# Second attention of a decoder layer: the output projection as three fp32r products of halves, and the probabilities' division as tensor-tensor operations of VectorE

## The chip, the cores and the metric

The kernel runs on the 8 cores of one Trainium2 chip. Core b computes batch row b; nothing is exchanged between cores. The metric is the device time of the slowest core in microseconds (us). A core has TensorE (PE in the rows; its weight loads are PEld), VectorE (DVE), ScalarE (ACT), GpSimd (POOL) and SyncE (SP, which here only issues transfers), each with an instruction stream of its own; the streams meet at semaphores that the program sets by hand. Matrix products land in PSUM, all other data lie in SBUF.

## The reference

For each batch row x (128 tokens x 512), with an adapter, pages of a key/value cache and a position chosen by small integer inputs:

```
x = x + attn1(x @ adapter.T)                  # 32 heads of 16, causal, 8 key heads
x = x + ffn(attn2(x))
attn2: q, k, v = x @ Wq.T, x @ Wk.T, x @ Wv.T  # 32 query heads of 128, 8 key heads
       q, k = rope(rmsnorm(q)), rope(rmsnorm(k))
       keys, values = 512 cached ones (masked past the length) + 128 new ones
       p = softmax(q . keys / sqrt(128))
       o = p @ values
       return o @ Wo.T                         # 4096 -> 512
ffn:   x @ kernel + bias + two low-rank terms
```

## The kernel before

After the first attention the kernel works through the second one in eight groups, one key head with its four query heads (R2 = 4) each. Everything is fp32. For most products TensorE runs in the fp32r format; for these a tensor is split by hand: the high half is a copy rounded to fp32r, the low half is the tensor minus that copy, again in fp32r; a product a·b then becomes three fp32r products, high·high, high·low and low·high, summed in PSUM. Transposes, and the output projection of the second attention, are plain fp32.

TensorE does for group i, in program order (`middle_group`): scores of the heads 0 and 1 (three products for each half of the 640 keys), the last product P·V of group i−1 (`pv`), scores of the heads 2 and 3, the projection of the queries, keys and values of group i+1 (`proj`, weights `wg_h`, `wg_l`), two transposes of probabilities (`p2T`, four heads each), the transposes of the cached keys (`cached_kT`), the output projection of group i−1 (`wo2`: four fp32 products 128x512, each two rows in the trace), transposes of the queries (`q2T`), and then transposes of probabilities and P·V in turn. `p2T` waits head by head for `dv_norm`.

VectorE takes for each head the masked, scaled scores from PSUM with their maximum (`max2`, L662), and after ScalarE's exponential (`exp2`, L974) the reciprocal of the row's sum and the division (`norm2`, L674: a `tensor_scalar` that multiplies `prob[:, h]` in place by the 128x1 reciprocal in `stats`). Then it multiplies the queries of group i+1 by cosine and sine tables (`rope_q`, L588, L590), and it makes low halves (of transposed probabilities L681, keys L652, queries L636), half of the weights' high halves (L569), the running sum of the projections (L690), and the scaling of the new key by its norm (`scale_k`, L631).

ScalarE makes the other high halves (`PT_h` L982, `QT_h` L947, `V_h` L962, `wg_h` L968), squares and logarithms for the norms, and copies the attention output (`o2_out`, L987).

GpSimd, in its own order: the rotary sums of queries and key (`rope_q` L389, `rope_k` L394), four short Newton steps for the norms (L373 to L384), low halves of the projection weights (`split_weight`, L362, 128x768 each), of V (`split_v`, L399), and near the end of the FFN weight (`kernel_low`, L366).

SyncE issues the loads in order: for each i the projection weight of group i+3 (1.5 MB) and the output weight of group i+1 (1 MB, into one of two buffers `wo2_w`, `wo_w` in the rows).

The rows call the two-bank PSUM tiles `pair` and the one-bank tiles `bank`; `qk` and `qk_sin` are the queries and the key before and during the rotation.

## Time and profile before

| | |
|---|---|
| median of 3 runs | 207.84 us (207.37 to 208.58) |
| profiled execution | 208.1 us |
| span of its slowest core, core 1 | 206.3 us |
| spans of the eight cores | 202.4 to 206.3 us |
| busy on core 1: PE, DVE, ACT, POOL | 194.3, 148.1, 119.3, 102.8 us |
| granted TensorE clock on core 1, mean | 0.983 of full |

The span runs from the first to the last instruction of a core; the execution's own time is a little longer. Busy times are sums over the whole span. Adjacent operations of one engine overlap slightly in the records (a matrix product that lasts 0.39 can be followed by the next after 0.23), so the distance between two starts says what an operation costs its engine.

### The profile page before, as it was taken

How to read it: one execution, taken by the hardware profiler on the slowest of the kernel's cores; microseconds unless marked ns; L12 is line 12 of the kernel's file. 1: busy time of each engine (PE TensorE's matmuls, PEld its weight loads, DVE VectorE, ACT ScalarE, POOL GpSimd, SP SyncE). 2: the span in 40 equal slices, each digit the busy share in tenths (PEclk: the TensorE clock that was granted, in tenths of full speed). 3: DMA queues.
4: the chain of work that ended last, by engine and by line, in shares of the span. 5: the costliest groups of instructions: out<-in, count | busy, mean ns of one | idle time of the engine just before them, and what ended most of it. 6: DMA issues, size and time to landing. Idle time of an engine off the chain costs nothing.

```text
span 206.3 us, 3544 instructions; the slowest of 8 cores (202.4 to 206.3 us)
## 1 busy us (share of the span) xinstructions
PE 194.3 (94%) x1105; PEld 154.2 (75%) x1105; DVE 148.1 (72%) x390; ACT 119.3 (58%) x354; POOL 102.8 (50%) x125
## 2 busy tenths in 40 slices
PE   7669999899787999999999999999999999999994
PEld 6568553497587688688779868877995887777993
DVE  1710699447975969968898799877879987777441
ACT  2220789625158568657856774795577479564500
POOL 4600600372504794697399179539908954670000
PEclk9979999999969999999999999999999999999999
DMA  5699999679999904451623715253200500310001
GB/s 105 181 211 348 311 342 342 211 253 302 306 300 351 319 33 133 173 203 46 262 70 137 250 55 205 91 218 95 108 0 3 203 0 0 130 79 0 3 0 51
DMA packets 6388, 33.19 MB, mean 161 GB/s; under 512 B 1345, under 2 KB 1857, under 8 KB 3810
## 3 DMA queue, kind: packets, MB, share of 16 engines
q1 hardware_dynamic: 4898, 27.72, 40.2%
q0 software_dynamic: 1472, 5.24, 8.4%
q8 instruction: 9, 0.15, 0.3%
q14 instruction: 9, 0.07, 0.1%
HBM read 32.70 MB, written 0.26 MB: 160 GB/s over the span
## 4 chain that ended last, share of the span: by engine, by line
PE 75%; ACT 7%; DVE 5%; issue 5%; DMA 4%; SPq 1%; POOL 1%; DVEq 0%; ACTq 0%; POOLq 0%
PE bank L1413 12%; PE pair L1429 10%; PE bank L1376 6%; ACT p L869 5%; DMA wa<-in_w_qkv 4%; PE pair L1357 4%; PE pair L1361 4%; PE pair L1358 4%; PE pair L1376 3%; PE bank L1285 3%; PE bank L1286 2%; PE bank L1289 2%; PE pair L1457 2%; PE bank L1397 2%; PE pair L1322 2%
## 5 line engine op out<-in xcount | busy, mean ns | idle before, releaser
L362 POOL TENSOR_TENSOR wg_l<-w_raw,wg_h 128x768 fp32r<-128x768 f32 x26 | 47.7, 1866 | 15.7 <-ACT wg_h L968 13.9
L974 ACT ACTIVATE prob<-prob,stats 128x640 f32<-128x640 f32 x32 | 26.6, 832 | 15.7 <-DVE stats L662 15.7
L662 DVE CUSTOM_DVE_ANT_0 prob<-pair,key_mask,stats 128x640 f32<-128x640 f32 x32 | 28.0, 877 | 7.1 <-PE pair L1361 7.1
L389 POOL TENSOR_TENSOR qk<-qk,qk_sin 128x512 f32<-128x512 f32 x7 | 8.9, 1278 | 28.3 <-DVE qk_sin L590 28.2
L1357 PE MATMUL pair<-KT_h,QT_h 128*128 128x320 f32 x64 | 21.3, 332 | 0.5 <-DVE QT_l L641 0.5
L1429 PE MATMUL pair<-wo_w,OT 128*128 128x512 f32 x48 | 21.6, 593 | 0.0
L1361 PE MATMUL pair<-KT_h,QT_l 128*128 128x320 f32 x64 | 20.3, 318 | 0.1
L1358 PE MATMUL pair<-KT_l,QT_h 128*128 128x320 f32 x64 | 20.4, 318 | 0.0
L982 ACT ACTIVATE PT_h<-bank 128x512 fp32r<-128x512 f32 x26 | 15.4, 597 | 5.4 <-PE bank L1376 5.4
L399 POOL TENSOR_TENSOR V_l<-v_raw,V_h 128x512 fp32r<-128x512 f32 x8 | 11.7, 1462 | 13.6 <-ACT V_h L962 13.6
L681 DVE TENSOR_TENSOR PT_l<-bank,PT_h 128x512 fp32r<-128x512 f32 x26 | 17.2, 679 | 1.8 <-ACT PT_h L982 1.8
L674 DVE TENSOR_SCALAR prob<-prob,stats 128x640 f32<-128x640 f32 (+2 forms) x33 | 18.2, 575 | 0.3
L1376 PE MATMUL bank<-consts,prob 128*128 128x128 f32 x104 | 15.4, 273 | 0.1
L1429 PEld LDWEIGHTS pair<-wo_w,OT 128*128 128x128 f32 x48 | 8.7, 190 | 8.6 <-issue 8.6
L1357 PEld LDWEIGHTS pair<-KT_h,QT_h 128*128 128x128 f32 x64 | 12.6, 197 | 2.3 <-DVE QT_l L641 1.0
L1376 PEld LDWEIGHTS bank<-consts,prob 128*128 128x128 f32 x104 | 12.4, 140 | 1.5 <-issue 0.3
L1358 PEld LDWEIGHTS pair<-KT_l,QT_h 128*128 128x128 f32 x64 | 12.6, 197 | 0.8 <-issue 0.2
L869 ACT ACTIVATE p<-p,nm 128x128 f32<-128x128 f32 x32 | 12.3, 388 | 1.0 <-DVE nm L515 0.6
L1361 PEld LDWEIGHTS pair<-KT_h,QT_l 128*128 128x128 f32 x64 | 12.6, 196 | 0.4 <-DVE QT_l L636 0.4
L1413 PE MATMUL bank<-PT_h,V_h 128*128 128x512 f32 x28 | 12.9, 459 | 0.0
L1285 PE MATMUL bank<-wg_h,xT_h 128*128 128x512 f32 x28 | 11.3, 402 | 1.5 <-DVE wg_l L574 1.5
L1413 PE MATMUL bank<-PT_l,V_h 128*128 128x512 f32 x28 | 11.2, 400 | 0.0
(229 smaller groups left out, 505.3 us busy)
## 6 DMA issues: line engine op xcount, KB each, us to landing
w_raw<-in_w_qkv SPq DMA_DIRECT2D x8, 1536.0 KB, 8.0
wo_w<-in_w_o SPq DMA_DIRECT2D x8, 1024.0 KB, 6.0
wa<-in_w_qkv SPq DMA_DIRECT2D x4, 384.0 KB, 8.2
la<-in_lora_a SPq DMA_DIRECT2D x1, 1024.0 KB
wo<-in_w_o SPq DMA_DIRECT2D x1, 1024.0 KB, 20.1
kern<-in_lora_b SPq DMA_DIRECT2D x1, 1024.0 KB
kern<-in_ffn_kernel SPq DMA_DIRECT2D x1, 1024.0 KB
xT<-in_x_t SPq DMA_DIRECT2D x1, 256.0 KB, 3.3
```

The lines of the kernel that those rows point to most:

```text
L362: e.tensor_tensor(lo, raw, f32(hi), ALU.subtract).then_inc(ev("lo_w"), 1)
L662: e.tensor_tensor_reduce(out=prob[:, h, :].rearrange("p (a k) -> p a k", a=2), in0=pair[h % 2][:, :, 0:KEYS // 2], in1=key_mask[:, :].rear ...
L674: e.tensor_scalar(out=prob[:, h, keys], in0=prob[:, h, keys], scalar1=inv2[:, h:h + 1], scalar2=None, op0=ALU.mult).then_inc(ev("dv_norm"), 1)
L869: e.activation(p1[n % 3][:, j, :], p1[n % 3][:, j, :], ACT.Exp, bias=nm1[n % 3][:, j:j + 1], scale=-1.0, accum_out=sum1[:, r, h:h + 1]).th ...
L974: e.activation(prob[:, h, :], prob[:, h, :], ACT.Exp, bias=nm2[:, h:h + 1], scale=-1.0, accum_out=sum2[:, h:h + 1]).then_inc(ev("ac_exp2"), 1)
L1285: e.matmul(b4, xT_h[:, c, :], wg_h[w][:, c, 0:QC], start=(n == 0), stop=False)
L1357: e.matmul(o, QT_h[:, hc], KT_h[:, ks2], start=True, stop=False)
L1358: e.matmul(o, QT_h[:, hc], KT_l[:, ks2], start=False, stop=False)
L1361: last = e.matmul(o, QT_l[:, hc], KT_h[:, ks2], start=False, stop=True)
L1376: last = e.transpose(t[:, P * h:P * (h + 1)], prob[:, h, P * c:P * (c + 1)], ident)
L1413: last = e.matmul(b5, v, p, start=(c == 0 and m == 0), stop=(c == KC - 1 and m == 2))
L1429: last = e.matmul(wo2_bank(i), OT[:, P * h:P * (h + 1)], wo2_w[i % 2][:, h, :], start=(h == 0), stop=(h == R2 - 1))
```

## The change

The output projection of groups 0 to 6 becomes three fp32r products. For this the output weight and the attention output are split: ScalarE makes the high halves of the weight (`wo_h` in the rows, one 128x512 piece per head) and of the output (`OT_h`), GpSimd the weight's low halves (`wo_l`) of the heads 0 to 2, VectorE that of head 3 and the low half of the output (`OT_l`). There is one buffer of the raw weight in place of two, loaded in four pieces as soon as the low half of the former group's piece is made. The scaling of the new key moves from VectorE to ScalarE (but for the first key). The division becomes a `tensor_tensor` multiplication with the reciprocal broadcast along the row. The last group's projection stays fp32.

```diff
-        wo2_w = [sb(f"wo2_w{k}", [P, R2, D]) for k in range(2)]
+        wo2_w = sb("wo2_w", [P, R2, D])
...
-        own_h, own_l = s2("own_h", [P, KC - 3, D], R32), s2("own_l", [P, KC - 3, D], R32)
-        OT = s2("OT", [P, R2 * P])
+        wo2_h = s2("wo2_h", [P, R2, D], R32)
+        wo2_l = s2("wo2_l", [P, R2, D], R32)
+        OT_h, OT_l = s2("OT_h", [P, R2 * P], R32), s2("OT_l", [P, R2 * P], R32)
...
+        POOL_HEADS = range(R2 - 1)
...
         def sync_program(e):
...
+            def load_output_weight(g, h):
+
+                if g > 0:
+                    output_weight_low(e, g - 1, h)
+                e.dma_start(wo2_w[:, h, :], I["w_o2"][g, :, h, :]).then_inc(ev(f"ld_wo2_{h}"), 16)
...
             for i in range(GROUPS):
                 if i + 3 < GROUPS:
                     load_weight(i + 3)
-                if i + 1 < GROUPS:
-                    load_output_weight(i + 1)
+                if i > 0:
+                    for h in (0, 1, 2, 3):
+                        load_output_weight(i, h)
...
         def pool_program(e):
...
+            def split_output_weight(g, h):
+                raw, hi, lo = output_weight_piece(g, h)
+                output_weight_high(e, g, h)
+                since(e, "pe_wo2", g)
+                e.tensor_tensor(lo, raw, f32(hi), ALU.subtract).then_inc(ev("po_wo2l"), 1)
...
                 if 0 < i < GROUPS - 1:
                     split_v(i)
+                    for h in POOL_HEADS:
+                        split_output_weight(i - 1, h)
...
                 elif i + 2 == GROUPS:
                     for c in range(C // 2):
                         kernel_low(c)
+                    for h in POOL_HEADS:
+                        split_output_weight(i, h)
                     split_v(i + 1)
...
         def vector_program(e):
...
+            def o2_low(i):
+                e.wait_ge(ev("ac_o"), i + 1)
+                e.tensor_tensor(OT_l[:, :], b5, f32(OT_h[:, :]), ALU.subtract)\
+                    .then_inc(ev("dv_o"), 1)
...
             def norm2(i, h, keys=slice(0, KEYS)):
                 e.wait_ge(ev("dv_inv2"), R2 * i + h + 1)
-                e.tensor_scalar(out=prob[:, h, keys], in0=prob[:, h, keys], scalar1=inv2[:, h:h + 1], scalar2=None,
-                                op0=ALU.mult).then_inc(ev("dv_norm"), 1)
+                p = prob[:, h, keys]
+                e.tensor_tensor(p, p, inv2[:, h:h + 1].broadcast_to(list(p.shape)), ALU.mult).then_inc(ev("dv_norm"), 1)
...
                 max2(i, 3)
+                if i > 0:
+                    o2_low(i - 1)
                 inverse2(i, 2)
...
                 norm2(i, 3)
+                if i > 0:
+                    split_output_weight(i - 1, R2 - 1)
...
                 accumulate(i - 1)
-                scale_k(i + 1)
...
             def last_group():
                 i = GROUPS - 1
+                split_output_weight(i - 1, R2 - 1)
                 max2(i, 0)
+                o2_low(i - 1)
                 max2(i, 1)
...
         def scalar_program(e):
...
+            def scale_k(i):
+                e.wait_ge(ev("po_rstd"), norm_count(i))
+                e.wait_ge(ev("po_rope_k"), i)
+                k = qk[:, R2, :, :].rearrange("p a d -> p (a d)")
+                e.activation(k, k, ACT.Copy, scale=rstd[:, R2:R2 + 1]).then_inc(ev("ac_k_scale"), 1)
+
+            def split_output_weight(g, h):
+                raw, hi, lo = output_weight_piece(g, h)
+                output_weight_loaded(e, g, h)
+                since(e, "pe_wo2", g)
+                e.activation(hi, raw, ACT.Copy).then_inc(ev("ac_wo2h"), 1)
...
                 split_weight(2, 3)
+                for h in range(R2):
+                    split_output_weight(0, h)
...
+                split_output_weight(i, 0)
+                scale_k(i + 1)
                 q2T_high(i + 1)
                 pT2_high(i, 2)
                 pT2_high(i, 3)
+                split_output_weight(i, 1)
                 pT2_high(i, 4)
                 new_kT_high(i + 1)
...
+                v_high(i + 1)
+                split_output_weight(i, 2)
+                split_output_weight(i, 3)
...
         def tensor_program(e):
...
                     since(e, "ac_o", i - 1)
+                    since(e, "dv_o", i - 1)
...
+            def wo2_high(i, heads):
 
                 e.wait_ge(ev("ac_o"), i + 1)
                 for h in heads:
+                    output_weight_high(e, i, h)
+                    e.matmul(wo2_bank(i), OT_h[:, P * h:P * (h + 1)], wo2_h[:, h, :], start=(h == 0), stop=False)
+
+            def wo2_low(i):
+
+                o = wo2_bank(i)
+                e.wait_ge(ev("dv_o"), i + 1)
+                for h in range(R2):
+                    e.matmul(o, OT_l[:, P * h:P * (h + 1)], wo2_h[:, h, :], start=False, stop=False)
+                for h in range(R2):
+                    output_weight_low(e, i, h)
+                    last = e.matmul(o, OT_h[:, P * h:P * (h + 1)], wo2_l[:, h, :], start=False, stop=(h == R2 - 1))
+                last.then_inc(ev("pe_wo2"), 1)
```

On GpSimd a middle group, from the last Newton step to the rotary sums of the next group, was:

```order
L384 TENSOR_SCALAR stats<-stats 128x4
L362 TENSOR_TENSOR wg_l<-w_raw,wg_h 128x768 x4
L399 TENSOR_TENSOR V_l<-v_raw,V_h 128x512
L389 TENSOR_TENSOR qk<-qk,qk_sin 128x512
L394 TENSOR_TENSOR qk<-qk,qk_sin 128x128
```

and is now, in the changed kernel with its own line numbers:

```order
L404 TENSOR_SCALAR stats<-stats 128x4
L382 TENSOR_TENSOR wg_l<-w_raw,wg_h 128x768 x4
L425 TENSOR_TENSOR V_l<-v_raw,V_h 128x512
L421 TENSOR_TENSOR wo_l<-wo_w,wo_h 128x512 x3
L409 TENSOR_TENSOR qk<-qk,qk_sin 128x512
L414 TENSOR_TENSOR qk<-qk,qk_sin 128x128
```

Three low halves of the output weight of the group before now stand between V's low half and the rotary sums.

On VectorE, from a group's fourth maximum to the rotary products of the queries, there stood:

```order
L662 ISA prob,stats<-pair,key_mask,stats 128x640
L662 ISA stats 128x1
L670 RECIPROCAL stats<-stats 128x1
L674 TENSOR_SCALAR prob<-prob,stats 128x640
L670 RECIPROCAL stats<-stats 128x1
L674 TENSOR_SCALAR prob<-prob,stats 128x640 x2
L588 TENSOR_TENSOR qk<-bank,tabs 128x512
L590 TENSOR_TENSOR qk_sin<-bank,tabs 128x512
```

and there stands now:

```order
L700 ISA prob,stats<-pair,key_mask,stats 128x640
L700 ISA stats 128x1
L690 TENSOR_TENSOR OT_l<-bank,OT_h 128x512
L708 RECIPROCAL stats<-stats 128x1
L713 TENSOR_TENSOR prob<-prob,stats 128x640
L708 RECIPROCAL stats<-stats 128x1
L713 TENSOR_TENSOR prob<-prob,stats 128x640 x2
L686 TENSOR_TENSOR wo_l<-wo_w,wo_h 128x512
L618 TENSOR_TENSOR qk<-bank,tabs 128x512
L620 TENSOR_TENSOR qk_sin<-bank,tabs 128x512
```

The divisions read two SBUF tensors, the low half of the output comes before three of them, and a low half of the output weight comes after the last.

On ScalarE, from the weights' high halves to the end of the group, there stood:

```order
L968 ACTIVATE wg_h<-w_raw 128x768 x2
L947 ACTIVATE QT_h<-pair 128x512
L982 ACTIVATE PT_h<-bank 128x512
L982 ACTIVATE PT_h<-pair 128x512
L982 ACTIVATE PT_h<-bank 128x512
L957 ACTIVATE KT_h<-bank 128x128
L962 ACTIVATE V_h<-v_raw 128x512
```

and there stands now:

```order
L1012 ACTIVATE wg_h<-w_raw 128x768 x2
L1024 ACTIVATE wo_h<-wo_w 128x512
L1018 ACTIVATE qk<-qk,stats 128x128
L991 ACTIVATE QT_h<-pair 128x512
L1040 ACTIVATE PT_h<-bank 128x512
L1040 ACTIVATE PT_h<-pair 128x512
L1024 ACTIVATE wo_h<-wo_w 128x512
L1040 ACTIVATE PT_h<-bank 128x512
L1001 ACTIVATE KT_h<-bank 128x128
L1006 ACTIVATE V_h<-v_raw 128x512
L1024 ACTIVATE wo_h<-wo_w 128x512 x2
```

The key's scaling and one high half now stand ahead of the queries' high half, the other three later.

## Rows read from the trace of the kernel before

**Rows 1.** The cores: span from first to last instruction, and mean granted TensorE clock.

```profile
core 1: 206.3 us, clock 0.983
```

**Rows 2.** One stretch: length; busy PE, PEld, DVE, ACT, POOL; granted clock; DMA share; GB/s.

```profile
109.44:127.27 17.83, 17.83 (x102) 14.58 (x102) 15.52 (x34) 12.05 (x33) 12.26 (x14) 1.00 0.41 149
```

**Rows 3.** Timeline of TensorE: start, length, engine, line, operation, out<-in.

```profile
127.11 0.31 PE L1357 MATMUL pair<-KT_h,QT_h 128*128 128x320 f32 x1
...
135.54 0.60 PE L1376 MATMUL pair<-consts,prob 128*128 128x128 f32 x4
...
136.85 3.60 PE L1429 MATMUL pair<-wo_w,OT 128*128 128x512 f32 x8
140.28 0.60 PE L1302 MATMUL pair<-consts,qk 128*128 128x128 f32 x4
...
141.62 0.39 PE L1413 MATMUL bank<-PT_l,V_h 128*128 128x512 f32 x1
141.85 0.60 PE L1376 MATMUL pair<-consts,prob 128*128 128x128 f32 x4
...
144.94 0.31 PE L1357 MATMUL pair<-KT_h,QT_h 128*128 128x320 f32 x1
```

**Rows 4.** Timeline of VectorE; in brackets idle time before, and what ended it.

```profile
130.27 0.55 DVE L674 TENSOR_SCALAR prob<-prob,stats 128x640 f32<-128x640 f32 x1
130.74 0.88 DVE L662 CUSTOM_DVE_ANT_0 prob<-pair,key_mask,stats 128x640 f32<-128x640 f32 x1
...
133.56 1.00 DVE L674 TENSOR_SCALAR prob<-prob,stats 128x640 f32<-128x640 f32 x2
135.73 0.69 DVE L588 TENSOR_TENSOR qk<-bank,tabs 128x512 f32<-128x512 f32 x1 [1.18 <-issue]
```

**Rows 5.** Timeline of GpSimd.

```profile
119.13 1.27 POOL L389 TENSOR_TENSOR qk<-qk,qk_sin 128x512 f32<-128x512 f32 x1 [4.99 <-DVE qk_sin L590]
...
123.13 7.31 POOL L362 TENSOR_TENSOR wg_l<-w_raw,wg_h 128x768 fp32r<-128x768 f32 x4
130.40 1.57 POOL L399 TENSOR_TENSOR V_l<-v_raw,V_h 128x512 fp32r<-128x512 f32 x1
137.10 1.27 POOL L389 TENSOR_TENSOR qk<-qk,qk_sin 128x512 f32<-128x512 f32 x1 [5.13 <-DVE qk_sin L590]
...
176.13 2.58 POOL L366 TENSOR_TENSOR wg_l<-kern,wg_h 128x512 fp32r<-128x512 f32 x2
```

**Rows 6.** Single lines: ns min/median/max; then one row of VectorE's timeline.

```profile
L631 DVE TENSOR_TENSOR qk<-qk,stats x8: 279/756/1866, 50.7 to 176.8; 128x128 f32<-128x128 f32 x8
L681 DVE TENSOR_TENSOR PT_l<-bank,PT_h x26: 674/678/694, 67.3 to 191.4; 128x512 fp32r<-128x512 f32 x26
L399 POOL TENSOR_TENSOR V_l<-v_raw,V_h x8: 1269/1552/1579, 64.8 to 181.6; 128x512 fp32r<-128x512 f32 x8
123.26 1.87 DVE L631 TENSOR_TENSOR qk<-qk,stats 128x128 f32<-128x128 f32 x1
```

**Rows 7.** Timeline of ScalarE, the high half of V.

```profile
180.87 0.63 ACT L962 ACTIVATE V_h<-v_raw 128x512 fp32r<-128x512 f32 x1 [0.81 <-PE bank L1413]
```

**Rows 8.** Transfers: issues, KB each, median us to landing.

```profile
w_raw<-in_w_qkv SPq DMA_DIRECT2D x8, 1536.0 KB, 8.0
```

**Rows 9.** Group 1: ScalarE's high half of V, VectorE's last two divisions.

```profile
78.17 0.62 ACT L962 ACTIVATE V_h<-v_raw 128x512 fp32r<-128x512 f32 x1
81.24 1.00 DVE L674 TENSOR_SCALAR prob<-prob,stats 128x640 f32<-128x640 f32 x2
```

**Rows 10.** Group 7 on VectorE: its first and second maximum.

```profile
181.69 0.88 DVE L662 CUSTOM_DVE_ANT_0 prob<-pair,key_mask,stats 128x640 f32<-128x640 f32 x1 [0.71 <-PE pair L1361]
183.27 0.88 DVE L662 CUSTOM_DVE_ANT_0 prob<-pair,key_mask,stats 128x640 f32<-128x640 f32 x1 [0.69 <-PE pair L1361]
```

**Rows 11.** Two stretches of 2 us, columns as in rows 2.

```profile
56.00:58.00 2.00, 1.46 (x6) 0.96 (x5) 2.00 (x5) 0.92 (x2) 0.00 (x0) 0.77 1.02 328
58.00:60.00 2.00, 2.00 (x10) 2.00 (x9) 1.36 (x5) 0.92 (x2) 0.00 (x0) 0.50 0.94 340
```

More of the change, by code:

```diff
@@ L254, in weight_piece, with output_weight_piece, output_weight_loaded, output_weight_high @@
             return w_raw[g % 2][:, c, :], wg_h[g % 2][:, c, :], wg_l[g % 2][:, c, :]
-        def output_weight_loaded(e, g):
-            e.wait_ge(ev(f"ld_wo2_{g % 2}"), 16 * (g // 2 + 1))
+        def output_weight_piece(g, h):
+            return wo2_w[:, h, :], wo2_h[:, h, :], wo2_l[:, h, :]
+        POOL_HEADS = range(R2 - 1)
+        def output_weight_loaded(e, g, h):
+            e.wait_ge(ev(f"ld_wo2_{h}"), 16 * (g + 1))
+        def output_weight_high(e, g, h):
+            e.wait_ge(ev("ac_wo2h"), R2 * g + h + 1)
+        def output_weight_low(e, g, h):
+            if h in POOL_HEADS:
+                e.wait_ge(ev("po_wo2l"), len(POOL_HEADS) * g + h + 1)
+            else:
+                e.wait_ge(ev("dv_wo2l"), g + 1)
         def weight_loaded(e, g):
@@ L933, in rstd_guess @@
                 since(e, "po_rstd", norm_count(i - 1) if i else 0)
-                since(e, "dv_k_scale", i)
+                if i == 1:
+                    e.wait_ge(ev("dv_k_scale"), 1)
+                since(e, "ac_k_scale", i - 1)
                 e.activation(rstd[:, cols], ln_ms[:, cols], ACT.Exp, scale=-0.5).then_inc(ev("ac_guess"), 1)
@@ L1328, in new_kT @@
                 e.wait_ge(ev("ac_sq"), 5 * (i + 1))
-                e.wait_ge(ev("dv_k_scale"), i + 1)
+                if i == 0:
+                    e.wait_ge(ev("dv_k_scale"), 1)
+                else:
+                    e.wait_ge(ev("ac_k_scale"), i)
                 e.transpose(b4[:, 0:P], qk[:, R2, :, :].rearrange("p a d -> p (a d)"), ident).then_inc(ev("pe_tkn"), 1)
@@ L1422, in wo2_bank_free @@
                     since(e, "dv_acc", i)
-            def wo2_heads(i, heads):
+            def wo2_high(i, heads):
                 e.wait_ge(ev("ac_o"), i + 1)
-                output_weight_loaded(e, i)
                 for h in heads:
-                    last = e.matmul(wo2_bank(i), OT[:, P * h:P * (h + 1)], wo2_w[i % 2][:, h, :],
-                                    start=(h == 0), stop=(h == R2 - 1))
-                if R2 - 1 in heads:
-                    last.then_inc(ev("pe_wo2"), 1)
+                    output_weight_high(e, i, h)
[5 more added lines that the diff above has]
+                    e.matmul(o, OT_l[:, P * h:P * (h + 1)], wo2_h[:, h, :], start=False, stop=False)
+                for h in range(R2):
+                    output_weight_low(e, i, h)
+                    last = e.matmul(o, OT_h[:, P * h:P * (h + 1)], wo2_l[:, h, :], start=False, stop=(h == R2 - 1))
+                last.then_inc(ev("pe_wo2"), 1)
             def wo2(i):
                 wo2_bank_free(i)
-                wo2_heads(i, range(R2))
+                wo2_high(i, range(R2))
+                wo2_low(i)
             def acc_T():
@@ L1449, in wo2T_last @@
                 i = GROUPS - 1
-                output_weight_loaded(e, i)
+                for h in range(R2):
+                    output_weight_loaded(e, i, h)
                 e.wait_ge(ev("ac_accT"), 1)
@@ L1456, in wo2T_last @@
                             for h in range(R2 // 2 * half, R2 // 2 * (half + 1)):
-                                last = e.matmul(outT_bank(o), wo2_w[i % 2][:, h, P * o:P * (o + 1)],
+                                last = e.matmul(outT_bank(o), wo2_w[:, h, P * o:P * (o + 1)],
                                                 OT_last[:, P * h:P * (h + 1)], start=(h == 0), stop=(h == R2 - 1))
@@ L1550, in last_group @@
                 wo2_bank_free(i - 1)
-                wo2_heads(i - 1, range(2))
+                wo2_high(i - 1, range(R2))
                 scores2(i, 3)
-                wo2_heads(i - 1, range(2, R2))
+                wo2_low(i - 1)
                 for heads in ((0, 1), (2,), (3,)):
```

41 lines of the change are left out of this document (19 added, 22 removed).

## The prediction, as it was made

> **What bounds the kernel now.** Read first the spans of the cores: the profiled execution took 208.1 us, its slowest core's span is 206.3 us [rows 1], so 1.8 us lie around it, and it is 0.26 us above the median of 207.84. Then the table by stretches: from 109.44 to 127.27 us, one group, TensorE is busy for all of 17.83 us at full clock, VectorE for 15.5, GpSimd for 12.3 [rows 2]; three more stretches, from 91.60 to 162.95, are like it. So in the middle groups TensorE alone sets the period. The order inside a group, from its timeline [rows 3]: group 4's scores begin at 127.11 (I call this 0), the transposes of the probabilities at 8.43, the output projection of the group before at 9.74 (3.43 us to the next start), and group 5 begins at 17.83. The transposes need VectorE's four divisions, head by head.
>
> VectorE's timeline beside it [rows 4]: the division of head 0 starts at 3.16, the last of the four ends at 134.56, which is 7.45; the rotary products of the queries follow at 8.62 after 1.18 us of idleness. GpSimd [rows 5]: four low halves of weights end at 3.3, the low half of V at 4.9, and it then idles 5.13 us until VectorE's rotary products let it add them.
>
> **The wait between VectorE and GpSimd.** The rows to look at longest are of operations that read two SBUF tensors. The key's scaling (L631, a product with a broadcast 128x1 factor, all in SBUF) takes 0.28 us at its shortest and 1.87 at its longest; low halves from PSUM (L681), at 0.67 to 0.69 in 26 cases, never vary [rows 6]. At 123.26 the scaling took 1.87, until 125.13, because GpSimd had begun four subtractions of 1.83 at 123.13, the first of which ends near 124.96 [rows 5, 6]. So such an operation of VectorE waits until GpSimd's current one is over (it was let in at 125.13 − 0.28 = 124.85, 0.1 before), and then goes ahead of GpSimd's next, for three of four were still to come. The other way round, the low half of V at 130.40 takes 1.57 instead of the shortest 1.27, with a division at its start, at 130.27 [rows 4 to 6]. The Trainium skill, "SBUF — State Buffer", section "Who interferes with whom", has this as a rule: a VectorE instruction with two SBUF inputs contends with a GpSimd instruction that reads SBUF, and whoever is first keeps the pair for the whole instruction. The trace agrees but for that last 0.1 us; by the rule's letter each of four hand-overs a group would cost that more, some 2.4 us on the sum below.
>
> **The change, part by part.**
>
> TensorE: per group 3.43 us of fp32 products become 12 products 128x512 of halves. Two of these in P·V start 0.23 us apart (141.62, 141.85) [rows 3], so 2.80: a gain of 0.63 per group, 4.4 us for seven groups. That is all the change can give.
>
> VectorE: (a) the division loses its fast form. In the scalar form 128x640 lasts 0.55 and gives way after 0.47. In the tensor-tensor form 128x128 takes 0.28 and 128x512 takes 0.69 [rows 4, 6], so 1.07 ns per column, 0.82 for 640, giving way after 0.74. Bounds: 0.55 (no change) and 0.88, the two-input operation on 128x640 that finds the maximum [rows 4]. I take 0.82, the same form; 1.08 us a group. (b) The low half of the attention output, after the fourth maximum: like an L681, 0.60 to the next. (c) One low half of the output weight, 0.60, between the last division and the rotary products. (d) The key's scaling leaves, 0.28 or up to 1.87 with its wait.
>
> Without any wait for GpSimd, (a) and (b) put the last division's end at 8.6 (part of their 1.68 us falls into waits for ScalarE that were there). Head 3's transpose wants it at 8.43 + 0.33 = 8.76. So VectorE's longer work alone would still be hidden, by 0.2 us; any further delay stands before TensorE.
>
> ScalarE: four high halves, 0.5 each (the like high half of V is 0.63, with 0.81 of idleness ahead) [rows 7], and the scaling, at most as long as the high half; 12 us of a group are busy [rows 2], so 2.3 more fit. The first high half waits until TensorE has read the former group's (15.7 in the layout below), the scaling for GpSimd's Newton steps, and the high halves of queries and probabilities are queued behind it. In the layout below it starts at 17.4, and TensorE's products that need those halves stand at 19.2 or later, so nothing is late; with the old period it would be at 14 and they at 15.7.
>
> Transfers: 1 MB loads become four of 256 KB, issued behind the 1.5 MB weight (8.0 us to landing) [rows 8]. Issued with GpSimd's last weight half, the weight lands about 8 us later and the first piece 1.3 us (a sixth) after it, some 14 into the group; ScalarE asks at about 16. Hidden by 2 us.
>
> GpSimd: three subtractions 128x512, of the form of L366 (two in 2.58) [rows 5], so 1.27 each, 1.25 apart: 3.8 us. By its sum it still fits: 12.3 + 3.8 is 16.1. But they stand behind V's low half and before the rotary sum, which is where VectorE has its divisions, and both read two SBUF tensors.
>
> **The loop.** Let e be the time at which GpSimd's fourth weight half ends. A division takes its turn at each border, as L631 did. It holds GpSimd up by about 0.55: V's low half lost 0.30 to a division of 0.55, of which the first 0.13 lay ahead of it, so I take the new 0.82 less the same 0.25, some 0.55. From e to the end of the last division: division 0 (0.55), V (1.25), three output-weight halves (3.75), divisions 1 and 2 between them (1.10), division 3 after the last (0.82 less 0.1): 7.37. The maxima and (b) run meanwhile: division 1 is ready at e + 3.0, about when the first output-weight half ends, and the sum is the same whichever wins there. Then (c), 0.52, and from the rotary products to GpSimd's sum 1.37 (135.73 to 137.10): 1.89. From that sum to the first weight half 4.00 (119.13 to 123.13), from there to V's low half 7.27, less the 0.1 that the scaling cost: 7.17 [rows 4, 5]. Together **20.4 us a period** in place of 17.83, a loop through GpSimd and VectorE that TensorE can't shorten. TensorE needs, from head 3's transpose to the next group, 144.94 − 135.87 − 0.63 = 8.44 [rows 3]; so the next group begins at e + 15.8, and e settles at 4.6 in a group, beyond 3.16, as assumed.
>
> Group 1: here V's low half waits for ScalarE's half of V (78.17 in the trace), which moves to about 79.1 behind the four new high halves; V's low half then ends near 81.05, when division 1 is ready. Three halves and three divisions end at 86.5 against 82.24 [rows 9], with 0.2 to spare: 4.0 − 0.63 = 3.4. Groups 2 to 6: 5 × (20.4 − 17.83) = 12.9. Group 7: its first maximum (181.69) now stands behind an output-weight half that ScalarE can split only after V's high half (180.87 to 181.5) and one more (0.5 each) [rows 7, 10]: 1.4 late. The next maximum waited 0.69 for TensorE, which takes up part, and the longer divisions add about 0.8: 1.5. Sum: 3.4 + 12.9 + 1.5 = 17.8; 208.1 + 17.8 = 225.9 for an execution like the profiled one, **225.6** at the median. The bounds of the division, 0.55 and 0.88, move it by 4 × 0.27 × 6 down and 4 × 0.06 × 6 up, −6.5 or +1.4.
>
> **Rivals.**
>
> *As intended, TensorE sets the period.* If a division with a broadcast factor didn't wait for GpSimd, the last would end at 8.6, before 8.76, and GpSimd's 16.1 would fit into 17.2. Then −4.4 and, in group 7, +1.1: 204.5, faster. For it: the sums of every engine fit. Against it: L631, the same operands, at 1.87 [rows 6]. It decides below 0.2 + 0.63 = 0.8 us of waiting per group. 10 in 100.
>
> *VectorE keeps the turn.* If, once let in, it runs its queued operations through while GpSimd stands, one wait replaces three: last division at e + 5.2, GpSimd's third half at e + 8.2, period 8.2 + 4.0 + 7.2 = 19.4. Then 3.0 + 5 × 1.6 + 1.5 = 12.5, so 220. For it: no row shows two such operations queued against a waiting GpSimd. 13 in 100.
>
> *Half of the collisions.* If GpSimd comes so late or early that one or two halves fall beside the maxima (which read PSUM and one SBUF tensor, as L681 does): 18.5 to 19.3 a period, 213 to 218. 11 in 100.
>
> *TensorE slows too.* Behind a stretch in which TensorE was busy for 1.46 of 2.00 us, its granted clock stood at 0.50, 1.2 of 2.4 GHz, for all of the next [rows 11]; with 3 us of idleness a group this may come often. But 1.7 us more on TensorE only moves e to 3.0 and the period to 20.5; other waits then add up to 0.5: 226 to 231. It is counted in the forecast.
>
> *No change*: 3 in 100, the first rival with 0.8 us of waiting.
>
> **Numbers.** The forecast has 63 in 100, its own range 219 to 231. Reaching to the half-collision and to the slow clock gives 212 to 232, which leaves out the first rival, no change, and some tails. About half a per cent is what a measurement of this kernel tells from no change. Faster 0.10, same 0.03, slower 0.87.
>
> **What would show it.** Right: divisions of over 1 us in groups 1 to 6, with GpSimd's output-weight halves between them; TensorE idle 2 to 3 us before the transposes of the probabilities; a period of 20 to 21 us; the projection at 2.8. Wrong: divisions of 0.8 each beside running GpSimd work, or a period of 17.2. It would also be wrong if ScalarE waited for the output-weight pieces.

## The result, and the profile after

The changed kernel takes **229.18 us** (median of 4 runs, 227.98 to 230.15) against 207.61 us (206.90 to 208.58) for the kernel before on the same chip: a ratio of 1.103, 95% interval 1.096 to 1.111. The forecast was 225.6 us, range 212 to 232. On the chips used below some cores held a granted clock of 0.81 for some microseconds of a group, and the kernel before had mean granted clocks down to 0.91 there, so runs are compared by the distance between GpSimd's rotary sums of the queries (the **period**) as well as by their time. The period is the mean over the five groups 2 to 6 unless said otherwise; before it is 17.80 us on all cores.

The profiled execution of the changed kernel took 229.66 us. Its slowest core and its fastest:

```profile
core 2: 227.8 us, clock 0.963
core 5: 223.4 us, clock 0.992
```

GpSimd on core 2 from one rotary sum (L409) to the next, where [rows 5] stood before (columns: start, length, engine, line, operation, out<-in, and idle time with what ended it):

```profile
88.51 1.31 POOL L409 TENSOR_TENSOR qk<-qk,qk_sin 128x512 f32<-128x512 f32 x1 [2.56 <-DVE qk_sin L620]
...
92.52 7.29 POOL L382 TENSOR_TENSOR wg_l<-w_raw,wg_h 128x768 fp32r<-128x768 f32 x4
99.76 1.88 POOL L425 TENSOR_TENSOR V_l<-v_raw,V_h 128x512 fp32r<-128x512 f32 x1
101.60 4.93 POOL L421 TENSOR_TENSOR wo_l<-wo_w,wo_h 128x512 fp32r<-128x512 f32 x3
109.09 1.29 POOL L409 TENSOR_TENSOR qk<-qk,qk_sin 128x512 f32<-128x512 f32 x1 [2.56 <-DVE qk_sin L620]
```

and VectorE beside it, where [rows 4] stood:

```profile
98.56 1.93 DVE L713 TENSOR_TENSOR prob<-prob,stats 128x640 f32<-128x640 f32 x1
...
102.08 0.68 DVE L690 TENSOR_TENSOR OT_l<-bank,OT_h 128x512 fp32r<-128x512 f32 x1
...
102.75 0.82 DVE L713 TENSOR_TENSOR prob<-prob,stats 128x640 f32<-128x640 f32 x1
...
103.57 3.64 DVE L713 TENSOR_TENSOR prob<-prob,stats 128x640 f32<-128x640 f32 x2
107.14 0.68 DVE L686 TENSOR_TENSOR wo_l<-wo_w,wo_h 128x512 fp32r<-128x512 f32 x1
107.74 0.68 DVE L618 TENSOR_TENSOR qk<-bank,tabs 128x512 f32<-128x512 f32 x1
```

Read the two together. GpSimd's fourth weight half ends at 99.81 (the forecast's e). The first division was issued at 98.56 and lasts 1.93 instead of 0.82, so it waited until about 99.67. V's low half, started at 99.76, lasts 1.88 instead of 1.27: it stood for the division. The next two divisions take 3.64 for what alone would be 1.56, with two output-weight halves beside them, which in turn stretch from 1.25 to 1.85. The rotary products, and with them GpSimd's sum, come after all of this. GpSimd has no idle time but the 2.56 us before its sum.

TensorE waits where the forecast put it, at the transposes of the probabilities, 2.1 us in this group:

```profile
105.47 0.33 PE L1443 MATMUL bank<-consts,prob 128*128 128x128 f32 x1 [0.67 <-DVE prob L713]
107.27 0.33 PE L1443 MATMUL bank<-consts,prob 128*128 128x128 f32 x1 [1.47 <-DVE prob L713]
107.43 0.60 PE L1443 MATMUL pair<-consts,prob 128*128 128x128 f32 x4
107.87 0.60 PE L1386 MATMUL pair<-consts,k_raw 128*128 128x128 f32 x4
108.23 1.83 PE L1496 MATMUL pair<-wo_h,OT_h 128*128 128x512 f32 x4
109.85 1.91 PE L1503 MATMUL pair<-wo_h,OT_l 128*128 128x512 f32 x4
```

Here four products take 1.6 us, since the granted clock fell behind that idleness, as these stretches of 2 us show (columns as in rows 2):

```profile
104.00:106.00 2.00, 1.13 (x8) 0.70 (x7) 2.00 (x2) 0.87 (x6) 2.00 (x2) 1.00 0.95 401
106.00:108.00 2.00, 0.73 (x7) 0.73 (x8) 2.00 (x3) 0.37 (x1) 0.53 (x1) 1.00 0.69 241
108.00:110.00 2.00, 2.00 (x10) 1.63 (x9) 2.00 (x6) 2.00 (x6) 0.91 (x1) 0.62 0.64 197
110.00:112.00 2.00, 2.00 (x7) 1.54 (x6) 2.00 (x5) 0.76 (x2) 1.68 (x5) 0.52 0.17 54
```

On core 5, whose clock is full in the same group, the projection takes 2.84 us (105.43 to 108.27) where the fp32 one took 3.43 [rows 3]:

```profile
105.43 1.17 PE L1496 MATMUL pair<-wo_h,OT_h 128*128 128x512 f32 x4
106.44 1.08 PE L1503 MATMUL pair<-wo_h,OT_l 128*128 128x512 f32 x4
107.36 1.07 PE L1506 MATMUL pair<-wo_l,OT_h 128*128 128x512 f32 x4
108.27 0.60 PE L1366 MATMUL pair<-consts,qk 128*128 128x128 f32 x4
```

### The profile page after: what moved, and what is told of

Same layout as the page of the kernel before. It is cut to its first block, busy times and chain, and to the rows that moved or that the text cites. A ratio compares the mean times of both kernels' runs of the same rounds, so it can differ in the third digit from the quotient of the medians.

```text
span 227.8 us, 3744 instructions; the slowest of 8 cores (223.4 to 227.8 us)
## 1 busy us (share of the span) xinstructions
PE 199.9 (88%) x1133; PEld 162.2 (71%) x1133; DVE 172.5 (76%) x397; ACT 135.6 (60%) x389; POOL 136.6 (60%) x146
## 4 chain that ended last, share of the span: by engine, by line
PE 48%; DVE 23%; ACT 16%; issue 7%; DMA 4%; POOL 2%; DVEq 0%; ACTq 0%; POOLq 0%
DVE prob L713 12%; PE bank L1480 9%; DVE prob L700 7%; ACT p L911 5%; ACT prob L1030 5%; PE bank L1443 5%; PE pair L1496 3%; PE pair L1503 3%; DMA lw<-in_adapters,rows 3%; PE pair L1506 2%; PE pair L1443 2%; ACT sq_junk L942 2%; PE pair L1214 2%; PE pair L1386 2%; PE pair L1534 2%
## 5 line engine op out<-in xcount | busy, mean ns | idle before, releaser
L382 POOL TENSOR_TENSOR wg_l<-w_raw,wg_h 128x768 fp32r<-128x768 f32 x26 | 47.5, 1857 | 16.9 <-ACT wg_h L1012 15.4
L713 DVE TENSOR_TENSOR prob<-prob,stats 128x640 f32<-128x640 f32 (+2 forms) x33 | 42.8, 1320 | 0.3
L421 POOL TENSOR_TENSOR wo_l<-wo_w,wo_h 128x512 fp32r<-128x512 f32 x21 | 33.5, 1621 | 1.1 <-ACT wo_h L1024 1.1
L1443 PE MATMUL bank<-consts,prob 128*128 128x128 f32 x104 | 17.7, 280 | 7.2 <-DVE prob L713 7.2
L1424 PE MATMUL pair<-KT_h,QT_h 128*128 128x320 f32 x64 | 20.6, 321 | 2.1 <-DVE stats L700 1.6
L719 DVE TENSOR_TENSOR PT_l<-bank,PT_h 128x512 fp32r<-128x512 f32 x26 | 17.2, 681 | 5.0 <-ACT PT_h L1040 5.0
L1024 ACT ACTIVATE wo_h<-wo_w 128x512 fp32r<-128x512 f32 x28 | 16.6, 624 | 7.2 <-PE pair L1506 7.2
L1428 PE MATMUL pair<-KT_h,QT_l 128*128 128x320 f32 x64 | 19.8, 310 | 0.1
L1425 PE MATMUL pair<-KT_l,QT_h 128*128 128x320 f32 x64 | 19.8, 309 | 0.0
L409 POOL TENSOR_TENSOR qk<-qk,qk_sin 128x512 f32<-128x512 f32 x7 | 9.1, 1295 | 17.0 <-DVE qk_sin L620 16.8
L425 POOL TENSOR_TENSOR V_l<-v_raw,V_h 128x512 fp32r<-128x512 f32 x8 | 12.6, 1575 | 10.7 <-ACT V_h L1006 10.7
L1424 PEld LDWEIGHTS pair<-KT_h,QT_h 128*128 128x128 f32 x64 | 12.0, 188 | 4.6 <-DVE stats L700 1.8
L1443 PE MATMUL pair<-consts,prob 128*128 128x128 f32 x56 | 10.0, 280 | 5.4 <-DVE prob L713 5.3
L1480 PE MATMUL bank<-PT_h,V_h 128*128 128x512 f32 x28 | 12.9, 460 | 0.0
L1425 PEld LDWEIGHTS pair<-KT_l,QT_h 128*128 128x128 f32 x64 | 12.0, 188 | 0.6
L1428 PEld LDWEIGHTS pair<-KT_h,QT_l 128*128 128x128 f32 x64 | 12.0, 188 | 0.4 <-DVE QT_l L663 0.4
```

The costliest lines, as they stand in the source:

```text
L382: e.tensor_tensor(lo, raw, f32(hi), ALU.subtract).then_inc(ev("lo_w"), 1)
L421: e.tensor_tensor(lo, raw, f32(hi), ALU.subtract).then_inc(ev("po_wo2l"), 1)
L713: e.tensor_tensor(p, p, inv2[:, h:h + 1].broadcast_to(list(p.shape)), ALU.mult).then_inc(ev("dv_norm"), 1)
L719: e.tensor_tensor(lo, pT2_bank(i, c), f32(hi), ALU.subtract)\
L1424: e.matmul(o, QT_h[:, hc], KT_h[:, ks2], start=True, stop=False)
L1425: e.matmul(o, QT_h[:, hc], KT_l[:, ks2], start=False, stop=False)
```

## The experiments

Theory 1 is the forecast's: a loop through GpSimd's output-weight halves, the divisions and the rotary products sets the period. The kernels of one call shared a chip and the runs of the kernel before on it.

| kernel | us, median (from, to) | before on that chip | period, us |
|---|---|---|---|
| changed, scalar division | 218.84 (218.26, 220.11) | 211.70 (210.95, 213.03) | 19.27 |
| before, tensor division | 214.12 (213.22, 214.69) | 211.70 | 17.82 at full clock |
| divisions on ScalarE | 214.56 (214.14, 215.14) | 211.70 | 18.35 at full clock |
| low halves once | 217.99 (217.34, 218.56) | 211.70 | 18.4 to 18.7 from group 3 on |
| key's scaling on VectorE | 228.41 (227.40, 230.60) | 210.66 (210.17, 212.03) | 20.6 to 20.7 |
| divisions on ScalarE, key later | 214.61 (213.95, 215.17) | 210.66 | 17.5 in group 2, mean 18.0 to 18.15 |
| low halves once, key on VectorE | 217.84 (216.43, 218.22) | 210.66 | 18.4 to 18.8, some 17.67, from group 3 on |
| two heads on GpSimd | 226.72 (225.91, 227.63) | 210.66 | 20.10 |
| changed, again | 228.99 (228.52, 229.51) | 215.14 (214.57, 216.11) | 20.56 to 20.68 |
| group 0 in fp32 | 217.14 (216.45, 218.12) | 215.14 | 17.50 at full clock |
| the same, weight on time | 208.69 (207.41, 209.54) | 207.97 (207.15, 209.42) | 17.50 at full clock |

**The changed kernel with the division in its scalar form.**

```diff
-                e.tensor_tensor(p, p, inv2[:, h:h + 1].broadcast_to(list(p.shape)), ALU.mult).then_inc(ev("dv_norm"), 1)
+                e.tensor_scalar(out=prob[:, h, keys], in0=prob[:, h, keys], scalar1=inv2[:, h:h + 1], scalar2=None,
+                                op0=ALU.mult).then_inc(ev("dv_norm"), 1)
```

> The changed kernel, but the division is again the scalar form (0.55 us long, gives way after 0.47). Theory 1, taking turns: VectorE and GpSimd take turns at the divisions and GpSimd's low halves of the output weight, whichever form the division has, and a period is GpSimd's loop; a shorter division shortens the loop by some 0.27 for each of four, so 19.6 to 19.8 us in place of 20.6, and 222 to 225 us in all. Theory 2, it is the tensor-tensor form that waits: then the scalar form would never be held, the period falls to TensorE's 17.2 and the kernel to 204 to 206. Theory 3, the length of VectorE's operations doesn't matter, only the number of waits: within 1 us of the changed kernel, 228 to 230.

Measured: 19.27 and 218.84, below theory 1's 19.6 to 19.8 and 222 to 225, and far from what the other two theories gave, 204 to 206 and 228 to 230. Part of the time came off outside the periods: group 1 takes 17.2 to 17.6 instead of 18.4 to 18.7, and the stretch behind the last sum 33.8 to 35.3 instead of 34.8 to 36.1. On core 5, VectorE and then GpSimd:

```profile
95.33 1.57 DVE L712 TENSOR_SCALAR prob<-prob,stats 128x640 f32<-128x640 f32 x1
...
99.69 2.97 DVE L712 TENSOR_SCALAR prob<-prob,stats 128x640 f32<-128x640 f32 x2
```

```profile
89.30 7.25 POOL L382 TENSOR_TENSOR wg_l<-w_raw,wg_h 128x768 fp32r<-128x768 f32 x4
96.51 1.55 POOL L425 TENSOR_TENSOR V_l<-v_raw,V_h 128x512 fp32r<-128x512 f32 x1
98.02 4.29 POOL L421 TENSOR_TENSOR wo_l<-wo_w,wo_h 128x512 fp32r<-128x512 f32 x3
```

The scalar form, 0.53 when alone, waits too: 1.57 for one, 2.97 for two. From the fourth weight half's end (96.55) to the last division's (102.66) it is 6.11 us, against 7.40 in the changed kernel (99.81 to 107.21). The difference of 1.29 is that of the periods, 1.3. So the tensor form makes the loop longer, but does not make it: with the projection's halves and the old division the period is still 1.47 above the kernel before.

**The kernel before with the tensor division alone** (the same two lines, the other way round).

> The kernel before with the tensor-tensor division alone; the projection stays fp32. Theory 1, taking turns: GpSimd has no output-weight halves, so only the division of head 0 meets its work; the last division ends near 8.3 in a group, before the 8.76 at which its transpose comes, and the period stays 17.83. Only group 7, where the divisions lie on the path, loses up to 0.8: 207.6 to 208.8. Rival, VectorE's longer divisions are what costs: 4 times 0.27 in each of seven groups, 7.6 us, so 215.

Measured: the period stays at 17.82 on the four cores of the die whose clock was full in the middle groups. On the other die, where stretches of each group stood at 0.81, it is 18.60 with TensorE all but busy throughout; the kernel before has no trace from this chip to set beside it. GpSimd on core 5:

```profile
117.03 1.28 POOL L389 TENSOR_TENSOR qk<-qk,qk_sin 128x512 f32<-128x512 f32 x1 [4.68 <-DVE qk_sin L590]
121.04 7.32 POOL L362 TENSOR_TENSOR wg_l<-w_raw,wg_h 128x768 fp32r<-128x768 f32 x4
128.30 1.90 POOL L399 TENSOR_TENSOR V_l<-v_raw,V_h 128x512 fp32r<-128x512 f32 x1
135.00 1.28 POOL L389 TENSOR_TENSOR qk<-qk,qk_sin 128x512 f32<-128x512 f32 x1 [4.80 <-DVE qk_sin L590]
```

A division holds V's low half up here too (1.90), and the 4.7 us of GpSimd's idleness swallow it. Group 1 is longer, 14.3 to 14.4 instead of 13.5, and so is the stretch behind the last sum, 34.3 instead of 33.6, which theory 1 had expected ("up to 0.8"); the median span of those four cores is 206.1 against 204.6. The time rose by 2.4, where the rival had 7.6. Per middle group the division alone costs nothing at full clock, the projection's halves with the old division 1.47, and both together 2.80: more than the sum of the parts, since a longer division counts inside the loop and not where GpSimd has time left.

**The changed kernel with the divisions of groups 1 to 6 on ScalarE.** VectorE's `norm2` leaves these groups, and ScalarE gets one per head, behind the exponentials:

```diff
+            def norm2(i, h):
+                e.wait_ge(ev("dv_inv2"), R2 * i + h + 1)
+                e.activation(prob[:, h, :], prob[:, h, :], ACT.Copy, scale=inv2[:, h:h + 1]).then_inc(ev("ac_norm"), 1)
```

> The changed kernel, but ScalarE makes the divisions of groups 1 to 6 (a copy with the reciprocal as its scale, about 0.83 us each, three of them behind the fourth exponential). GpSimd's work stays as it is. Theory 1, taking turns: with nothing of VectorE beside GpSimd's output-weight halves the loop opens, and the period falls to between TensorE's 17.2 and ScalarE's own sum, 14.4 of now and 3.0 more, 17.5; with the squares of the norms queued behind the divisions some waits come back, so 17.3 to 18.5 a period, 206 to 213 in all. Rival, GpSimd has simply too much work for a group: its period stays at 20 or more and the kernel above 222. Rival, ScalarE becomes the bound: 18.5 to 19.5, 213 to 219.

Measured: 18.35 on every core of the die at full clock, 2.25 below the changed kernel, with all of GpSimd's output-weight halves still there. So the halves alone are not the cost. The time, 214.56, lies above theory 1's 206 to 213, as group 1 takes 16.6 to 16.9 here too, where the kernel before takes 13.5. But TensorE does not set 18.35 there: on core 5 ScalarE, and then GpSimd, show another loop, which holds the three divisions that the experiment itself put behind the fourth exponential.

```profile
108.03 0.41 ACT L1020 ACTIVATE qk<-qk,stats 128x128 f32<-128x128 f32 x1 [0.76 <-POOL stats L400]
...
117.99 2.26 ACT L1037 ACTIVATE prob<-prob,stats 128x640 f32<-128x640 f32 x3
...
121.15 0.28 ACT L963 ACTIVATE sq_junk<-bank 128x128 f32<-128x128 f32 x1
```

```profile
104.38 1.30 POOL L409 TENSOR_TENSOR qk<-qk,qk_sin 128x512 f32<-128x512 f32 x1 [1.64 <-DVE qk_sin L620]
...
122.72 1.30 POOL L409 TENSOR_TENSOR qk<-qk,qk_sin 128x512 f32<-128x512 f32 x1 [1.61 <-DVE qk_sin L620]
```

The key's scaling, which the change moved to ScalarE, waits for GpSimd's Newton steps (3.65 us after the sum); high halves, exponentials, divisions and squares are queued behind it, the rotary products wait for the squares, and the next sum comes 14.69 after the scaling: 18.34. I call this loop B, and the forecast's loop A.

**Loop B cut: the same kernel, with the scaling later on ScalarE.**

```diff
-                scale_k(i + 1)
                 q2T_high(i + 1)
                 pT2_high(i, 2)
                 pT2_high(i, 3)
+                scale_k(i + 1)
```

> The kernel with the divisions of groups 1 to 6 on ScalarE (period 18.35, of cores at full clock too), and the key's scaling moved on ScalarE behind the high halves of the queries and of two sets of probabilities. Theory 1: that kernel is held by loop B: GpSimd's last Newton step, the scaling that waits for it, and everything ScalarE has queued behind, up to the squares that the rotary products wait for. With the scaling later the wait of 0.8 us is gone and TensorE sets the period: 17.2 to 17.6, so 204 to 208 on a chip whose cores keep their clock. Rival: ScalarE's amount of work holds it (16.8 us busy, with waits that only move): 18.0 or more, 211 or more.

Two periods on core 5 (columns as in rows 2), the first at nearly full clock, the second not:

```profile
85.44:102.94 17.50, 17.50 (x103) 15.48 (x102) 13.74 (x31) 16.65 (x43) 16.15 (x16) 0.95 0.47 120
102.94:121.48 18.54, 18.54 (x106) 16.46 (x106) 14.18 (x31) 16.77 (x43) 16.16 (x16) 0.91 0.49 159
```

17.5 in the first, with TensorE busy throughout, so loop B was what held the kernel without this edit (18.35). The time did not follow (expected 204 to 208, measured 214.61): this chip's clock fell in most groups, which lengthens them now that TensorE sets the period, and group 1 takes 16.65 to 16.84 us where it took 13.5.

**The changed kernel with the scaling back on VectorE** (`scale_k(i + 1)` again behind `accumulate(i - 1)`).

> The changed kernel with one part undone: the new key's scaling is back on VectorE. The period below is the mean distance between GpSimd's rotary sums of the queries from the second to the seventh, 20.6 us in the changed kernel. Theory 1: the loop through GpSimd's output-weight halves, the divisions and the rotary products (loop A) sets that period, and ScalarE's new wait for GpSimd's Newton steps before the key's scaling (loop B) lies behind it. So the period stays at 20.4 to 20.8, and the time at 226 to 230. Rival: the scaling on ScalarE, with the queries' and probabilities' high halves queued behind it, is what costs in the changed kernel; then the period falls by 1 us or more, and the time below 223.

Measured: 20.61 to 20.71. In the changed kernel ScalarE's new wait costs the period nothing. Behind the last sum this kernel takes 33.9 us, the changed one 34.8 to 36.1, so the scaling's place may cost something there; I did not follow that.

**The changed kernel with one output-weight half fewer on GpSimd.** VectorE makes that half too, behind its last division.

```diff
-        POOL_HEADS = range(R2 - 1)
+        POOL_HEADS = range(R2 - 2)
```

> The changed kernel with the output weight's low halves of two heads on GpSimd and of two on VectorE, in place of three and one. Theory 1 (loop A): from the fourth weight half to the last division one half of 1.25 fewer, and one of 0.6 more on VectorE behind the divisions: 20.6 - 0.65, so a period of 19.9 to 20.1 and 223 to 226. Rival, the number of turns alone counts, which stays four: 20.6. Rival, VectorE's amount of work counts: 21.2, 230 or more.

Measured: 20.10 on all cores, at the edge of theory 1's 19.9 to 20.1. Both rivals (20.6 and 21.2) fall. The time, 226.72, lies above theory 1's 223 to 226: behind the last sum six of the cores take 36.2 to 36.5 us.

**GpSimd's output-weight halves for group 0 alone, and that with the scaling on VectorE.** Both leave out the low halves of three heads in the later groups.

```diff
-                    for h in POOL_HEADS:
+                    for h in POOL_HEADS if i == 1 else ():
                         split_output_weight(i - 1, h)
```

> The changed kernel without GpSimd's low halves of the output weight after those of group 0, which all later groups use (so the low part of three heads' weights is that of group 0); all else, the tensor-tensor divisions too, stays. Theory 1, taking turns: only the division of head 0 still meets GpSimd, as before the change; the last one ends near 8.6 to 9.2 and the period is 17.2 to 17.7, so 204 to 208 but for the first group, which keeps its 3 to 4 us: 207 to 212. Rival, the longer row of VectorE's own operations sets the period: 19 or more, above 218. Rival, the single buffer of the output weight, loaded late, holds ScalarE up: above 215 with ScalarE's high halves waiting for transfers.

> The kernel with GpSimd's output-weight halves for group 0 alone (period 18.4 to 18.7; the later groups use those of group 0, a part of the computation left out), and the key's scaling back on VectorE. Theory 1: with loop A cut, loop B through the scaling on ScalarE was what held it; without both 17.2 to 17.8, and 204 to 209. Rival: the first division's wait for GpSimd's last weight half (1.92 in place of 0.8), which delays the third and fourth maximum, holds it: 18.4 or more, 213 or more.

Theory 1 failed here, the second time in a form that had loop B added. Without those halves the period should have been TensorE's; from group 3 on it stayed at 18.4 to 18.7 in the first kernel, and at 18.4 to 18.8 in the second but for six groups of 17.65 to 17.69 (group 2 took about 19.7 on most cores of both). In the first kernel ScalarE waited for transfers on two cores only, 1.2 and 2.2 us in all, so the late single buffer does not hold it. The second kernel has both outcomes side by side. VectorE on core 2:

```profile
117.12 0.82 DVE L719 TENSOR_TENSOR prob<-prob,stats 128x640 f32<-128x640 f32 x1
...
135.02 1.95 DVE L719 TENSOR_TENSOR prob<-prob,stats 128x640 f32<-128x640 f32 x1
136.89 0.87 DVE L706 CUSTOM_DVE_ANT_0 prob<-pair,key_mask,stats 128x640 f32<-128x640 f32 x1
```

Where division 0 had its turn ahead of the last of the projection weights' halves (0.82) the period was 17.67; where it came after that half (1.95, waiting) the third maximum queued behind it, and the period was 18.45. Over all cores the six short groups are those in which division 0 went ahead of that half, and no other group of these two kernels is so. This fits the rival, division 0's wait, as a third hold; no edit takes this wait alone away, so it is not shown. In the kernel before with the tensor division alone, division 0 lasted 0.87 in these groups and did not wait; in the changed kernel it waits (1.93, above), inside loop A.

**A version meant to beat both**, from the divisions on ScalarE with the key later: group 0's projection in fp32, so that group 1 stays as before. Of the edit these are the main lines; VectorE's remaining divisions are scalar again, its output-weight half in the last group comes later, and the FFN weight is loaded later.

```diff
-                if i > 0:
+                if i > 1:
                     split_output_weight(i - 1, R2 - 1)
...
+                if i == 0:
+                    e.wait_ge(ev("ac_o"), 1)
+                    for h in range(R2):
+                        output_weight_loaded(e, 0, h)
+                        last = e.matmul(wo2_bank(0), OT_0[:, P * h:P * (h + 1)], kern[:, h, :],
+                                        start=(h == 0), stop=(h == R2 - 1))
```

It ran beside the changed kernel unaltered.

> The changed kernel as it is, beside the next one on the same chip. Period 20.6 to 20.7 whatever the clock, 1.09 to 1.11 of the kernel before.

The period was as expected, the ratio (of the medians) not: 1.064, because the kernel before was at 215.14 on this chip. Two cores of its profiled run, whose clocks differ most between the dies:

```profile
core 1: 225.9 us, clock 0.963
core 5: 227.4 us, clock 0.920
```

Their periods are 20.64 and 20.66. In the kernel before, TensorE sets the period, and the cores of core 5's die had a median span of 212.9 us, at mean granted clocks of 0.91 to 0.94, against 204.6 at 0.975 to 1.00 for the other die; in the changed kernel the dies have 225.6 and 225.9. So on this chip the clock lengthened the kernel before and hardly the changed one.

> A version meant to beat both: the kernel with the divisions of the middle groups on ScalarE and the key's scaling later, with the projection of group 0 in fp32 as before (so that group 1 gets no high or low half of the output weight, and VectorE divides there, in the scalar form), and in the last group VectorE's low half of the output weight behind its second maximum in place of ahead of its first. Theory 1: group 1 takes 13.5 us again (16.6 in the kernel without this), groups 2 to 6 17.2 to 17.5 at full clock in place of 17.8, the last is as before: 2 to 3 us less than the kernel before, a ratio of 0.985 to 0.995. Rival: the products of halves leave TensorE no idle time, and the lowered clock of 0.81 that the kernel with divisions on ScalarE showed for some us of each group takes the gain back: a period of 18.0 or more, 1.00 to 1.01.

> The version with group 0's projection in fp32, mended: there TensorE waited 3.8 us in group 1 for pieces of the output weight (the wait for group 0's pieces asked for those of group 1 too) and then ran a stretch at 0.50 of its clock, so that group 2's sum came 24 to 26 us after group 1's. Now group 0's pieces have semaphores of their own and group 1's are issued with them. Theory 1: 13.3, then 17.2 to 17.6 in each group whose clock is full; cores at full clock have spans of 200 to 202, 3 us less than the kernel before on cores at full clock. Rival: without that stall the rest of the loop through GpSimd shows, and the groups stay at 18 or more at full clock too.

The first attempt had a stall of its own making: TensorE waited 3.0 to 4.5 us for weight pieces. Mended, it takes 208.69 us against 207.97, ratio 1.002, interval 0.999 to 1.005: the same as the kernel before, not faster. On core 6, at full clock throughout, one period is

```profile
98.11:115.62 17.51, 17.51 (x105) 15.19 (x104) 13.76 (x31) 16.67 (x43) 16.15 (x16) 1.00 0.59 187
```

with TensorE busy all the time. That is 0.3 us a group below the kernel before; group 2 gives 1.5 back (19.2 instead of 17.7, as its divisions come later in the group than group 1's), and from the last sum to the end such a core takes 32.8 us instead of 33.6. That is less than 1 us in all; the expected 3 did not come.

## Why the prediction was right, and where it was short

**What bounds it, the wait, and the loop** were right, and the terms of the period close. Forecast and measured on core 2 [rows 4, 5]: from e to the last division's end 7.37 and 7.40; from there to the sum 1.89 and 1.88; sum to first weight half 4.00 and 4.01; the four halves 7.17 and 7.29. Together 20.4 and 20.58. Groups that begin in a stretch at half clock take about 20.77, so the mean is 20.60 to 20.69 over the cores. A division held GpSimd up by 0.60 (1.25 to 1.85), where 0.55 was taken. The loop is shown by experiments, not only read: the period falls when an edit shortens the loop (scalar division, by 1.3 where 0.8 to 1.0 was expected; two heads on GpSimd, by 0.5 as expected) and stays where an edit lies outside it (the scaling).

ScalarE waited for no output-weight piece in these groups. **The division's price** of 0.82 is measured at 0.82 (102.75). **TensorE's gain** was 0.59 a group instead of 0.63, and none of it reaches the period.

**Sum of the terms**: 17.8 forecast, 21.6 between the medians. The terms that were mis-sized are group 1's, groups 2 to 6's and, on the slowest core, group 7's:

- Groups 2 to 6: 12.9 forecast; 2.80 times 5, or 14.0, on core 5, and 14.3 on core 2.
- Group 1: 3.4 forecast, 5.1 measured (13.52 to 18.63 on core 5). The 0.6 of VectorE's output-weight half was left out of this group; 0.63 of TensorE's gain was taken off though the loop doesn't see it; and V's high half moved by 1.2 instead of 0.9. On core 5 VectorE's last divisions, and its half behind them (GpSimd's sum follows at 85.55):

```profile
80.06 3.61 DVE L713 TENSOR_TENSOR prob<-prob,stats 128x640 f32<-128x640 f32 x2
83.59 0.68 DVE L686 TENSOR_TENSOR wo_l<-wo_w,wo_h 128x512 fp32r<-128x512 f32 x1
```

- Behind the last sum: 1.5 forecast for group 7; 1.2 more than before on core 5, 2.4 on core 2. The first maximum is late as laid out, behind a low half that waits for ScalarE (core 2, below). The cores with 1.2 have TensorE at full clock there; the other five, with 3.4 us at 0.50 at or behind the last sum (core 2 from 190.4), have 2.1 to 2.4 more.

```profile
202.01 1.36 DVE L686 TENSOR_TENSOR wo_l<-wo_w,wo_h 128x512 fp32r<-128x512 f32 x1 [1.58 <-ACT wo_h L1024]
203.29 0.87 DVE L700 CUSTOM_DVE_ANT_0 prob<-pair,key_mask,stats 128x640 f32<-128x640 f32 x1
```

**TensorE slows too** was counted in the forecast with the remark that it moves e to 3.0 and adds up to 0.5 of other waits: right for the period, where it adds 0.2 (below), but behind the last sum it stands on the path. **The sum by the rule's letter** (the Trainium skill, "SBUF — State Buffer", section "Who interferes with whom", with the lock held for the whole instruction) was 2.4 us more. The trace stays with the shorter hand-over: division 0's release, 98.56 + 1.93 − 0.82 = 99.67, lies 0.14 ahead of the recorded end at 99.81.

**The rivals.** *As intended* fell; its 17.2 was not reached even with the loops cut (17.5). *VectorE keeps the turn* (19.4) fell: in the groups of 20.58 the last two divisions take 1.8 us each, with a GpSimd half between them. *Half of the collisions* fell: in these groups each of the four took a turn as laid out, though division 1, ready about when a GpSimd operation ended, lasted only 0.82, so the sign "divisions of over 1 us" holds for three of four. In the groups of 20.77 the order is another, since TensorE's late scores bring division 0 after V's low half has begun (core 2, where the first maximum starts 2.0 ahead of e instead of 3.4):

```profile
120.46 1.85 DVE L713 TENSOR_TENSOR prob<-prob,stats 128x640 f32<-128x640 f32 x1
125.41 2.57 DVE L713 TENSOR_TENSOR prob<-prob,stats 128x640 f32<-128x640 f32 x2
```

```profile
120.32 1.31 POOL L425 TENSOR_TENSOR V_l<-v_raw,V_h 128x512 fp32r<-128x512 f32 x1
121.58 4.98 POOL L421 TENSOR_TENSOR wo_l<-wo_w,wo_h 128x512 fp32r<-128x512 f32 x3
```

GpSimd is done at 126.56, and the last two divisions both end after that, the second at 127.98: from e (120.38) 7.60 instead of 7.40. These 0.2 are what the late scores add to the period.

**What the forecast missed** though it cost nothing beyond loop A here: loop B, and division 0's wait with the output-weight halves gone. It had said that without any wait for GpSimd the last division ends 0.2 us in time. Neither experiment that took loop A away reached TensorE's period: 18.35 with the divisions on ScalarE, a part of which those divisions made themselves, and 18.4 to 18.8 with the halves left out. So taking away the longest wait returned only a part of what it cost.

## What to carry to other kernels

Before adding a two-operand SBUF operation to GpSimd, look at what VectorE runs in the same stretch: here 3.8 us of work that fitted by its sum cost 2.8 us a group together with the longer divisions, and 1.5 with the old ones, because VectorE's and GpSimd's operations took turns. When a loop across engines sets the period, write it down as a chain of starts with a duration from a row for each link; here it came within 0.2 us of the period and within 0.5 us for the edits inside the loop, and cutting it showed the next wait, not the sum of an engine's work.

## What the runs showed of the hardware that was not expected

The scalar division waits for GpSimd as the tensor form does: 1.57 instead of 0.53 beside GpSimd's weight halves, with one SBUF tensor and a 128x1 factor as operands. The Trainium skill, "SBUF — State Buffer", section "Who interferes with whom", says that `tensor_scalar` can run in a mode that takes the shared pair of ports and then contends; this trace agrees in that it waits; which mode ran, the trace does not show.

GpSimd's small steps feel VectorE as well: in the kernel with the low halves made once, on core 5, one 128x5 Newton step took 0.94 us instead of 0.19, with two casts of 128x768 on VectorE (144.28 to 145.29) over it:

```profile
144.14 0.19 POOL L397 TENSOR_TENSOR stats<-stats 128x5 f32<-128x5 f32 x1
144.41 0.94 POOL L399 TENSOR_TENSOR stats<-stats 128x5 f32<-128x5 f32 x1
```

The granted clock reads a third value in these traces, beside full and the 0.50 behind idle stretches: 0.81, for some microseconds of a group, on two or four cores of a die at once, also with TensorE busy throughout. With the divisions on ScalarE and the key later, on core 5:

```profile
100.00:101.00 1.00, 1.00 (x10) 1.00 (x9) 0.00 (x0) 1.00 (x6) 1.00 (x2) 0.81 0.97 344
```

Where TensorE sets the period this lengthens it (of the two periods of that kernel above, the one with 0.95 in the mean took 17.50, the one with 0.91 took 18.54); the changed kernel, which waits elsewhere, kept 20.64 and 20.66.
